# A streamed transformer layer: token-shifted rows laid by SBUF-to-SBUF transfers in place of three matrix products per item

## What was changed

The three products and the shift matrices are gone. A new tile `h` in SBUF takes the shifted rows by four SBUF-to-SBUF transfers per item, issued by SyncE in step 0 once `x_added` shows the last chunk added: three for the shifted half (partitions 0 to 111 to 1 to 112, 112 to 126 to 113 to 127, and partition 127 of the chunk before to partition 0) and one for the unshifted half. Each moves runs of 64 values, 256 bytes. `moments_of_rows` and `normalise_rows` read `h` in place of `f_ps`. `h_ready` counts 64 per item. The wait that kept `f_ps` from being overwritten before the item before was done moves to `value_up`.

```diff
-    ident, mask, shift, rotary, scale = ahead.take("ident mask shift rotary scale")
+    ident, mask, rotary, scale = ahead.take("ident mask rotary scale")
...
-                   (shift[:], dram["L1_shift"]),
...
+    SPREAD = P - 16
...
+        h = sb("h", [P, NC, D])
...
+            def shift_rows(b, item):
+
+                sp.wait_ge(x_added, b.of(NC, NC))
+                sp.sem_inc(shift_begun, 1)
+                if item >= 1:
+                    sp.wait_ge(hn_ready, b.of(1, 0))
+                x = xk[:, item % 2]
+                sp.dma_start(h[1:SPREAD + 1, :, W:D], x[0:SPREAD, 1:NC + 1, W:D]).then_inc(h_ready, 16)
+                sp.dma_start(h[SPREAD + 1:P, :, W:D], x[SPREAD:P - 1, 1:NC + 1, W:D]).then_inc(h_ready, 16)
+                sp.dma_start(h[0:1, :, W:D], x[P - 1:P, 0:NC, W:D]).then_inc(h_ready, 16)
+                sp.dma_start(h[:, :, 0:W], x[:, 1:NC + 1, 0:W]).then_inc(h_ready, 16)
...
                     if exists(n + off):
                         move_v(j.plus(off), n + off, at)
+                    if c == 0 and exists(n - 2):
+                        shift_rows(j.plus(-2), n - 2)
...
             def keep_x(j, n):
...
-                    pool.wait_ge(h_ready, j.plus(-2).of(1, 1))
+                    pool.wait_ge(h_ready, j.plus(-2).of(64, 64))
...
             def moments_of_rows(b):
-                dve.wait_ge(h_ready, b.of(1, 1))
+                dve.wait_ge(h_ready, b.of(64, 64))
                 for c in range(NC):
-                    last = dve.bn_stats(stats[:, c, :], f_ps[:, c * D:(c + 1) * D])
+                    last = dve.bn_stats(stats[:, c, :], h[:, c, :])
...
                 for c in range(NC):
-                    last = dve.tensor_scalar(hn[:, c, :], f_ps[:, c * D:(c + 1) * D], moments[:, c, 0:1],
+                    last = dve.tensor_scalar(hn[:, c, :], h[:, c, :], moments[:, c, 0:1],
                                              rstd[:, c:c + 1], ALU.subtract, ALU.mult)
...
-            def shifted_rows(b, item):
-
-                pe.wait_ge(x_added, b.of(NC, NC))
-                if item >= 1:
-                    pe.wait_ge(y_ready, b.of(1, 0))
-                x = xk[:, item % 2]
-                out = chunks(f_ps[:])
-                pe.matmul(out[:, :, 0:W], ident[:], x[:, 1:NC + 1, 0:W], start=True, stop=True)
-                pe.matmul(out[:, :, W:D], shift[:, 0, :], x[:, 1:NC + 1, W:D], start=True, stop=False)
-                pe.matmul(out[:, :, W:D], shift[:, 1, :], x[:, 0:NC, W:D], start=False,
-                          stop=True).then_inc(h_ready, 1)
...
             def value_up(j, n, k):
                 if k == 0:
                     pe.wait_ge(hnT_kept, j.plus(-2).of(1, 1))
+                    if n >= 3:
+                        pe.wait_ge(y_ready, j.plus(-2).of(1, 0))
...
-                    if c == 0 and exists(n - 2):
-                        shifted_rows(j.plus(-2), n - 2)
```

More of the change, by code:

```diff
@@ L177, in streamed_transformer_weights @@
     ahead = Ahead(nc, ctx, "f1", {
-        "ident": [P, P], "mask": [P, 2, P], "shift": [P, 2, P], "rotary": [P, 4, NC, W], "scale": [P, 2, L, W],
+        "ident": [P, P], "mask": [P, 2, P], "rotary": [P, 4, NC, W], "scale": [P, 2, L, W],
         "w_qkv": [D, L, 3 * H * W], "ln_g": [D, L], "ln_b": [D, L],
         "b1": [P, L, 2, 3], "b2": [P, L, D]})
-    ident, mask, shift, rotary, scale = ahead.take("ident mask shift rotary scale")
+    ident, mask, rotary, scale = ahead.take("ident mask rotary scale")
     w_qkv, ln_g, ln_b, b1, b2 = ahead.take("w_qkv ln_g ln_b b1 b2")
@@ L780, in streamed_transformer_phase @@
         biased, y_ready, y_stored = sem("biased"), sem("y_ready"), sem("y_stored")
-        move_begun, keep_begun = sem("move_begun"), sem("keep_begun")
+        move_begun, keep_begun, shift_begun = sem("move_begun"), sem("keep_begun"), sem("shift_begun")
         load_begun, store_begun, copy_begun = sem("load_begun"), sem("store_begun"), sem("copy_begun")
@@ L3971, in constants @@
                                      NEG_BAND).astype(np.float32)
-    out["L1_shift"] = np.stack([j == i + 1, (i == P - 1) & (j == 0)], axis=1).astype(np.float32)
     half = np.arange(0, 64, 2).astype(np.float32)
```

## What the kernel has to compute

```python
def shift_token(t):
    t1, t2 = jnp.split(t, 2, axis=-1)
    t2 = jnp.pad(t2, ((0, 0), (1, 0), (0, 0)))[:, :-1]
    return jnp.concatenate([t1, t2], axis=-1)

def _layer(x, wqkv, qs, ksc, wo, lg, lb, w1, b1, w2, b2):
    h = shift_token(x)
    ...                                  # q, k, v; l2norm; rotary; attention in windows of 64
    x = x + o @ wo
    h = shift_token(x)                   # the shift that is changed
    mu = h.mean(-1, keepdims=True)
    var = h.var(-1, keepdims=True)
    h = (h - mu) / jnp.sqrt(var + 1e-05) * lg + lb
    h = h @ w1 + b1
    a, g = jnp.split(h, 2, axis=-1)
    h = a * jax.nn.gelu(g, approximate=False)
    x = x + h @ w2 + b2
    return x
```

## Where the time went without the edit

| | before |
|---|---|
| time, median of 3 runs | 6076.57 us (6062.24 to 6083.52) |
| the profiled execution: its own time | 6074.97 us |
| its span in the profile | 6072.7 us |
| mean granted TensorE clock | 0.97 |
| TensorE (PE) busy | 5573.6 us, 92% of the span |
| VectorE (DVE) busy | 4361.4 us, 72% |
| ScalarE (ACT) busy | 3847.7 us, 63% |
| GpSimd (POOL) busy | 2916.3 us, 48% |
| the shift product of line 1377 | starts from 2026.1 to 3487.4 us of the span |

### Profiler output for the unedited kernel

How to read it: one execution, slowest core, us unless ns; L and a number is a source line. 1 busy time by engine, 2 the same in 40 slices (tenths; PEclk the granted TensorE clock), 3 DMA queues, 4 the chain that set the end, 5 groups by cost and what they waited for, 6 DMA issues and landing times. The chain is left out here.

```text
span 6072.7 us, 102272 instructions
## 1 busy us (share of the span) xinstructions
PE 5573.6 (92%) x32809; PEld 2952.2 (49%) x32809; DVE 4361.4 (72%) x11291; ACT 3847.7 (63%) x8213; POOL 2916.3 (48%) x2774
## 2 busy tenths in 40 slices
PE   8888888699997999999999989999999999987868
PEld 3443443422222666666666634444444444445558
DVE  5666565277886777777787778887888888867655
ACT  2444444266665777777777667777777777755436
POOL 1225325467766766666766533223323323324458
PEclk8999999799998999999999999999999999999979
DMA  2001001311100111111111100000000000013123
GB/s 48 22 22 43 23 18 44 89 48 34 43 26 23 42 35 33 36 32 40 47 44 41 38 21 11 13 20 11 13 20 11 13 20 11 11 42 112 54 95 97
DMA packets 303989, 219.33 MB, mean 36 GB/s; under 512 B 27858, under 2 KB 279636, under 8 KB 302948
## 3 DMA queue, kind: packets, MB, share of 16 engines
q1 hardware_dynamic: 289332, 182.51, 11.3%
q0 software_dynamic: 12544, 29.71, 1.4%
q10 hardware_dynamic: 1584, 0.59, 0.0%
HBM read 97.11 MB, written 73.87 MB: 28 GB/s over the span
## 5 line engine op out<-in xcount | busy, mean ns | idle before, releaser
L3877 PE MATMUL a_scores_ps<-a_kT,a_q_mixed 128*128 128x512 f32 x2048 | 1046.5, 593 | 3.7 <-ACT a_probs L3689 3.1
L3887 PE MATMUL a_acc_ps<-a_probsT,a_v_post 128*128 128x512 f32 x2048 | 1042.9, 592 | 0.4 <-DVE a_probsT L3782 0.4
L3689 ACT ACTIVATE a_probs<-a_scores_ps,a_neg_max 128x512 f32<-128x512 f32 x1024 | 702.3, 686 | 428.3 <-DVE a_neg_max L3772 418.3
L3772 DVE TENSOR_REDUCE a_neg_max<-a_scores_ps 128x1 f32<-128x512 f32 x1024 | 692.8, 677 | 202.8 <-PE a_scores_ps L3877 198.9
L3782 DVE STREAM_TRANSPOSE a_probsT<-a_probs 128x512 f32<-128x512 f32 x1024 | 715.0, 698 | 135.6 <-PE a_acc_ps L3887 112.2
L3694 ACT ACTIVATE a_probs<-a_probs,a_inv_sum 128x512 f32<-128x512 f32 x1024 | 727.6, 711 | 0.8 <-DVE a_inv_sum L3777 0.8
L3099 DVE CUSTOM_DVE_ANT_0 a_masked<-a_pair_ps,a_mask_row 128x512 bf16<-128x512 f32 (+3 forms) x1024 | 461.1, 487 | 293.8 <-PE a_pair_ps L3190 271.3
L2900 ACT ACTIVATE a_probsT<-a_pair_ps 128x1024 f32<-128x1024 f32 (+3 forms) x512 | 359.0, 703 | 473.9 <-PE a_pair_ps L3202 469.9
L3887 PEld LDWEIGHTS a_acc_ps<-a_probsT,a_v_post 128*128 128x128 f32 x2048 | 389.0, 190 | 490.9 <-issue 488.8
L3877 PEld LDWEIGHTS a_scores_ps<-a_kT,a_q_mixed 128*128 128x128 f32 x2048 | 384.6, 190 | 476.3 <-issue 441.1
L3638 POOL TENSOR_TENSOR a_q_mixed<-a_qT,a_pre 128x512 f32<-128x512 f32 x248 | 250.0, 1039 | 761.7 <-PE a_scores_ps L3877 761.7
(11 more groups left out here) (419 smaller groups left out, 11715.7 us busy)
## 6 DMA issues: line engine op xcount, KB each, us to landing
f_v_even<-f_v_odd SPq DMA_DIRECT2D x224, 130.0 KB, 2.3
a_v<-a_v_rows SPq DMA_DIRECT2D x256, 64.0 KB, 2.0
f_x_tiles<-routed_x SPq DMA_DIRECT2D x72, 193.0 KB
attention_out<-a_s_out SPq DMA_DIRECT2D x48, 256.0 KB, 2.3
routes_y_rows<-a_zeros SPq DMA_DIRECT2D x32, 256.0 KB
a_parts<-routes_y_rows SPq DMA_DIRECT2D x32, 256.0 KB, 3.5
f_x<-x_after SPq DMA_DIRECT2D x32, 256.0 KB, 2.8
f_gx<-x_after SPq DMA_DIRECT2D x32, 256.0 KB, 3.2
```

The lines of the kernel that those rows point to most:

```text
L3689: act.activation(probs[:, n % NPR, :], scores_ps[n % NS][:], ACT.Exp, bias=neg_max[:, n % NS:n % NS + 1], scale=1.0, accum_out=row_sum[:, ...
L3772: dve.tensor_reduce(neg_max[:, n % NS:n % NS + 1], scores_ps[n % NS][:], AX.X, ALU.max, negate=True).then_inc(max_ready, 1)
L3877: pe.matmul(scores_ps[n % NS][:], q_mixed[:, g % 2, i].rearrange("f a q -> f (a q)"), kT[:, par, :], start=True, stop=True).then_inc(score ...
L3887: pe.matmul(acc_ps[par][:], v_post[:, g, i, :], probsT[:, g % NT, i, :], start=(p == 0), stop=(p == U - 1)).then_inc(products_done, 1)
```

## On the chip

New time over old: 0.989, so faster.

The changed kernel took 6012.75 us, the median of four runs (6003.18 to 6022.13), against 6080.05 us for the kernel before in the runs beside it. The ratio is 0.989, with a 95% interval of 0.9871 to 0.991: it is faster by 67 us, and the interval holds 55 to 78 us. The forecast was 36 us.

A forecast was written before the change was run, and what follows sets the result against it. TensorE was taken as the bound, busy 90.45 of 94 us. Removing 1.30 us of products from each of 32 items gives 41.6 us; 85% of it, 36 us, gave 6040 us, range 6018 to 6080 us.

The forecast's parts named there:

- TensorE bounds the kernel where the change acts: In the stretch of the change, TensorE was taken as the bound, busy 90.45 of 94 us; VectorE had 72.59.
- 1.30 us per item, 41.6 us in all, the most that can be won here: The three products hold TensorE 1.30 us per item; over 32 items 41.6 us was claimed as the largest possible gain.
- I take 85% of it, 36 us, since other engines come closer to bounding: Of the 41.6 us, 36 us was expected, because other engines come closer to bounding a shortened step.
- h (the shifted rows) is there near 2650.3, and with small pieces 1 us later, which leaves 0.7 us: Four transfers in step 0: issues 2.4 us, landed at 4.7 us, small pieces 1 us more, 0.7 us before the moments.
- 9 us of landing, and 6118 us: Slower case: small pieces land in 9 us, VectorE stands 2.6 us per item, costing 83 us; chance of slower 0.15.

## Review

### Why the prediction was wrong in its size, and right in its direction

**The main cause.** The kernel got 67 us faster (6080.05 to 6012.75 us), since each of the 32 items of the phase (one layer of one batch) got 2.33 us shorter, 47.64 to 45.31 us from one to the next. 1.30 us are the three products on TensorE, which bound the phase. The other 1.03 us are VectorE's. With the products ahead of them the scores came 1.3 us later, and so VectorE's 4-value product `neg_max` and its neighbour `lvar_eps` fell on GpSimd operations of 1.0 to 1.3 us and stood until those ended (1.0 us and 1.2 us for 0.16 us of work). VectorE left the step late, and TensorE waited for it: 30.6 us in 25 items before, 6.0 us in 26 after. Two runs show it. The kernel before, with nothing changed but GpSimd's addition of the bias moved to an earlier place, got 39 us faster (ratio 0.9935, 0.9915 to 0.9956). The changed kernel, with the three products put back unused, took as long as the one before or a little longer (ratio 1.0012, 1.0001 to 1.0024).

**"TensorE bounds the kernel where the change acts": right, but not the whole.** It was busy 96% of the stretch, and it was read as the sole bound. The 4% of idle time hid a wait for VectorE in each item. In step 0, the part of an item in which the products stand, the work goes in a ring: TensorE makes the scores, VectorE works on them and frees a bank, and TensorE goes on in that bank. So what shortens VectorE's part of it counts too.

**"1.30 us per item, 41.6 us in all, the most that can be won here": this is the step that failed.** The products' length was read rightly: VectorE's wait for the scores behind them fell from 1.81 to 0.51 us. But a removed length is no upper bound where another engine's operations have durations that depend on when they start. The 30 distances between items came to 70 us, of which the last item, with its open wait for the transfers, gave 5 us back. The sign for it stood in the same timeline: `neg_max` with 0.99 and 1.18 us, and with 0.16 us elsewhere, was passed over.

**"I take 85% of it, 36 us, since other engines come closer to bounding": wrong in sign.** The share that came through was 180% of the products (2.33 of 1.30 us), and with the end of the phase 67 of 41.6 us.

**"h (the shifted rows) is there near 2650.3, and with small pieces 1 us later, which leaves 0.7 us": it held for about half of the items, and that the others cost nothing was luck.** The sum had `h` complete 4.7 us after the last addition to the rows, 5.7 us with the margin. The four issues took 0.66, 0.94, 0.69 and 0.69 us, more than the 0.59 us assumed. VectorE came for `h` 5.6 us after the addition. In 13 of 28 items, between 2100 and 3400 us, `h` was not there and VectorE waited, 5.3 us in all and 0.7 us at most, so it landed up to 6.3 us after the addition: the first issue came up to 1.0 us after it, or the landing took up to 3.8 us from the start of the last issue, against the 2.3 us assumed. One of the two longest waits, in rows of VectorE, then GpSimd:

```profile
2947.37 0.87 DVE L1163 BATCH_NORM_STATS2 f_lstats<-f_h 128x6 f32<-128x128 f32 x4 [0.70 <-DMA f_h<-f_xk]
...
2948.70 0.25 DVE L1168 TENSOR_SCALAR f_lvar_eps<-f_lmoments 128x4 f32<-128x4 f32 x1
...
2947.63 1.29 POOL L935 TENSOR_TENSOR f_xb<-f_xk,f_b 128x512 f32<-128x512 f32 x1
```

`lvar_eps`, behind the wait, ends with GpSimd's addition of the bias (2948.95 against 2948.92) whether it starts late or in time, within 0.06 us in 12 of the 13 items; in an item without the wait it stands 0.92 us for its 0.17 us of work. So the late `h` only took the place of a hold, which the prediction did not know of. The kernel with no shift and no transfers had the same distance between items, 45.30 us, which shows that the waits cost nothing.

**"9 us of landing, and 6118 us": did not come.** The pieces of 256 bytes landed 2.4 us after the start of the last issue where nothing else held them, about as fast as the long runs of the moves of v (2.3 us), and after 3.8 us in the slowest item in which VectorE waited for them.

### What to carry to other kernels

Before a removed operation is priced at its length, look at what stands behind it on the other engines: a small operation whose duration in the timeline is several times its shortest may be held by another engine, and then its cost changes when anything ahead of it moves. Add start and duration of such an operation, and look for the engine whose operation ends at the same moment. And when a gain comes out larger than the work removed, see whether the surplus can be had alone: moving one GpSimd instruction gave 39 us here, with no other change.

### What the runs showed of the hardware

- VectorE's `TENSOR_TENSOR` on two SBUF inputs of 4 values took 0.16 us, and up to 1.18 us when a GpSimd `TENSOR_TENSOR` on 128x512 values was running. All 139 long executions of it and of `lvar_eps` in the kernel before, and all 125 in the changed one, ended within 0.06 us of a GpSimd operation.
- Not every GpSimd operation that reads SBUF holds it. In the changed kernel 63 of the short executions of `neg_max` lie wholly inside a GpSimd power of 128x8 values that lasts 1.67 us (one of them is 2630.95 to 2631.11 inside 2630.32 to 2631.99) and took no longer than alone. Why a power does not hold it is open.
- VectorE operations with an input in PSUM were not held: in the kernel before, `inv_sum` (4 values, 0.16 to 0.18 us) and `o` (0.42 to 0.43 us) lay wholly inside a GpSimd `TENSOR_TENSOR` on 128x512 values over 150 times each and kept their durations.
- An SBUF-to-SBUF transfer of one partition and four runs of 256 bytes took SyncE 0.69 us to issue, as long as one of 128 partitions (0.69 us); one of 15 partitions took 0.94 us, where the one of 112 took 0.66 us.
